# Single transposes between the matmuls of three projections in a two-layer graph attention kernel

## The chip, the cores and the metric

The kernel runs on one core of a Trainium2 chip. The metric is device time in microseconds (us) from launch to the last output, lower is better. Engines are named as in the profile: PE (TensorE matmul), PEld (its weight loads, which overlap the matmuls), DVE (VectorE), ACT (ScalarE), POOL (GpSimd), SP (SyncE, which issues the DMAs). PSUM is the memory that PE writes, SBUF the one it reads.

## The reference

For each of B = 128 graphs of N = 128 nodes with D = 512 features, two graph attention layers follow each other, each with a residual and a normalisation. Cut to what matters:

```python
def gat(x, mask, W, a_src, a_dst, bias, concat):
    xl = (x @ W).reshape(B, N, H, F)
    e = leaky_relu(asrc[:, :, None, :] + adst[:, None, :, :], 0.2)
    attn = softmax(where(mask, e, -1e9), axis=1)
    out = einsum('bsdh,bshf->bdhf', attn, xl)
    return (concat or mean over heads)(out) + bias
h = elu(gat(x, mask, W1, ..., concat=True))      # 4 heads x 256
h = gat(h, mask, W2, ..., concat=False)          # 1024 -> 512
x = layernorm(x + h)
# second layer, 512 -> 512, one head
Wh = x @ W
attention = softmax(where(adj > 0, leaky(s_i + s_j), -9e15), axis=1)
x = layernorm(x + leaky(attention @ Wh))
```

## The kernel before

Each graph passes through six stages, and a step of the outer loop works on one graph in each stage: step i holds the first projection of graph i (`xw1`), the first attention and the second projection of graph i-1 (`pt1`, `av1`, `ht`, `hw2`), the second attention of graph i-2 (`pt2`, `av2`), the third projection of graph i-3 (`x1t`, `xw3`) and the third attention of graph i-4 (`av3`). There are 133 steps, and all stages on PE have a graph in steps 4 to 127. Each engine has its own program; its order is the order in which its `step` is written, and the engines meet only at semaphores (names that end in `_s`).

A product in single precision is made of three matmuls, high times high, high times low and low times high (`split_matmul`, L339), so every operand is split on ACT (a copy to the high half) and DVE or POOL (the rest). The weights of the layer are the moving operand: 344 columns three times per k for `xw1` (PSUM tensor `wide`), 258 columns twice per k for `xw3` (`wide`) and `hw2` (`pair`). The stationary operand is a 128x128 block of x, x1 or h, and each matmul has its own weight load.

Four things are transposed on PE, 128x128 at a time, with the identity as the moving operand: x1 (`x1t`, L467, four blocks into `score`), the four heads of p1 (`pt1`, L385, into `score`), p2 (`pt2`, L394, one block into `wide`), and h in two halves of four (`ht`, L421, into `heads`). In each group of four the first transpose waits for the data and the last one signals.

What hangs on these signals, in each engine's own order:

- ACT, from `x1_halves` on: x1's high half (L621) after `x1t`, then `xt_halves` (L542, the high half of the next graph's x), `leaky3`, `normalise3`, `exp3`, `p3_halves`, `p1_halves` (L573, after `pt1`), `leaky2` (L601), `exp2`, `leaky_out3`, `elu_exp` twice, `xl_halves`, `root_guess`, `ht_halves` of the first half (L587).
- POOL: `xt_rest` (L975) after `xt_halves`, `residual_bias` (L967), `scores2` (L961).
- DVE: `p3_rest` (L876), `p1_rest` (L778), `negative_max` of e2 (L766), `att_xl`, `bias_xl` (L758, which reads the first projection out of `wide`), and later `ht_rest` of the first half (L795).
- PE: `av3` waits for `p3_lo_s`, `xw3` for `xl_s` of the same step because it writes `wide` again, `hw2` for `ht_hi_s` and `ht_lo_s` of the first half.

The order of PE's step before:

```python
xw1(i, r, [0]); x1t(i - 3, r - 3); xw1(i, r, [1, 2]); pt1(i - 1); xw1(i, r, [3])
av3(i - 4); av1(i - 1)
xw3(i - 3, [0, 1]); ht(i - 1, 0); xw3(i - 3, [2, 3]); pt2(i - 2); ht(i - 1, 1)
hw2(i - 1, [0, 1]); av2(i - 2); hw2(i - 1, [2, 3, 4, 5, 6, 7])
```

Of the kernel before, what the change touches and what calls it, by code (L numbers as in the profile page):

```python
# [30 lines left out]
P = 128  # L31
# [5 lines left out]
def resnorm_gat_kernel(nc, x, x_t, adj_t, w1, a_src1, a_dst1, b1, w2, a_src2, a_dst2, b2, w3, a3, out):  # L37
    B, N, D = x.shape
    H, F = a_src1.shape
    HF = H * F  # L40
    assert N == P and D % P == 0 and F == 256 and D == 512
    KT1, KT2, KT3 = D // P, HF // P, D // P
    C1 = HF + 2 * H
    C1P = C1 // 3
    C2 = D + 4
    C2P = C2 // 2
# [10 lines left out]
    with ExitStack() as ctx:  # L57
        def sb(name, shape, dt=F32):
            return ctx.enter_context(nc.sbuf_tensor(name, shape, dt))
# [4 lines left out]
        ident = sb("ident", [P, P])  # L64
        not_eye = sb("not_eye", [P, P], BF16)
        minus_one, eps = sb("minus_one", [P, 1]), sb("eps", [P, 1])
        w1_hi, w1_lo = sb("w1_hi", [P, KT1, C1], F32R), sb("w1_lo", [P, KT1, C1], F32R)
        w2_hi, w2_lo = sb("w2_hi", [P, KT2, C2], F32R), sb("w2_lo", [P, KT2, C2], F32R)
        w3_hi, w3_lo = sb("w3_hi", [P, KT3, C2], F32R), sb("w3_lo", [P, KT3, C2], F32R)
# [19 lines left out]
        p1_n = sb("p1_n", [P, H, N])  # L89
        ex, h = sb("ex", [P, HF]), sb("h", [P, HF])  # L90
# [6 lines left out]
        y2, x1 = sb("y2", [P, D]), sb("x1", [P, 2, D])  # L97
# [17 lines left out]
        heads = ctx.enter_context(nc.psum_tensor("heads", [P, 2, 512], F32))  # L115
        score = ctx.enter_context(nc.psum_tensor("score", [P, 512], F32))
# [37 lines left out]
        def live(g):  # L154
            return not isinstance(g, int) or 0 <= g < B

        def before_end(g):
            return not isinstance(g, int) or g < B

        def is_step(i, n):  # L160
            return isinstance(i, int) and i == n

        def wait(eng, s, g, per=1, short=0):
            if not isinstance(g, int) or g >= 0:
                eng.wait_ge(s, g * per + (per - short))
# [35 lines left out]
        def wait_weight(eng, us):  # L201
            eng.wait_ge(w_hi_made, us[-1] + 1)
            eng.wait_ge(w_lo_made, us[-1] + 1)
            eng.wait_ge(wa_hi_made, parts[us[0]][0][0])
            eng.wait_ge(wa_lo_made, parts[us[0]][0][0])
# [126 lines left out]
        def _(pe):  # L332
            pe.wait_ge(consts_made, 1)

            def split_matmul(dst, k, kts, lhs, rhs):
                n = 0
                for a, b in ((0, 0), (0, 1), (1, 0)):
                    for ch, d in enumerate(dst):
                        mm = pe.matmul(d, lhs[a], rhs[b](ch), start=(k == 0 and n == 0),  # L339
                                       stop=(k == kts - 1 and n == 2), skip_group_check=True)  # L340
                    n += 1
                return mm

            def xw1(g, r, kts):

                c = r % 2
                if not live(g):
                    return

                def columns(k, chunks):  # L350
                    return split_matmul(
                        [wide[:, ch, 0:C1P] for ch in chunks], k, KT1,
                        (xt_hi[:, c, k * P:(k + 1) * P], xt_lo[:, c, k * P:(k + 1) * P]),
                        (lambda n: w1_hi[:, k, chunks[n] * C1P:(chunks[n] + 1) * C1P],
                         lambda n: w1_lo[:, k, chunks[n] * C1P:(chunks[n] + 1) * C1P]))

                if kts[0] == 0:
                    wait(pe, xt_hi_s, g)
                    wait(pe, xt_lo_s, g)
                    wait(pe, xl_s, g - 1)  # L360
                    wait(pe, wh_lo_s, g - 4)
                    wait(pe, p2_lo_s, g - 3)
                if is_step(g, 0):

                    for k in kts:
                        pe.wait_ge(w_hi_made, k + 1)
                        pe.wait_ge(w_lo_made, k + 1)
                        mm = columns(k, (0, 1))
                    if kts[-1] == KT1 - 1:
                        wait_weight(pe, PARTS1)  # L370
                        for k in range(KT1):
                            mm = columns(k, (2,))
                else:
                    for k in kts:
                        mm = columns(k, (0, 1, 2))
                if kts[-1] == KT1 - 1:
                    mm.then_inc(xw1_s, 1)

            def pt1(g):

                if live(g):
                    wait(pe, p1_n_s, g)
                    wait(pe, x1_lo_s, g - 2)
                    for k in range(H):
                        mm = pe.transpose(score[:, k * N:(k + 1) * N], p1_n[:, k, :], ident[:, :])  # L385
                    mm.then_inc(pt1_s, 1)

            def pt2(g):

                if live(g):  # L390
                    wait(pe, p2_s, g)
                    if before_end(g + 2):
                        wait(pe, xl_s, g + 2)
                    pe.transpose(wide[:, 2, 0:N], p2[:, :], ident[:, :]).then_inc(pt2_s, 1)  # L394
# [18 lines left out]
                                           skip_group_check=True)  # L413
                        mm.then_inc(av1_s, 1)

            def ht(g, half):
                if live(g):
                    wait(pe, h_s, g, 2, 1 - half)
                    for k in range(4):
                        f = half * 4 + k  # L420
                        mm = pe.transpose(heads[:, half, k * P:(k + 1) * P], h[:, f * P:(f + 1) * P], ident[:, :])  # L421
                    mm.then_inc(ht_s, 1)

            def hw2(g, kts):

# [26 lines left out]
            def av2(g):  # L452

                if live(g):
                    wait(pe, p2_hi_s, g)
                    wait(pe, p2_lo_s, g)
                    wait(pe, x2_hi_s, g)
                    wait(pe, x2_lo_s, g)
                    av_wide(score[:, :], p2_hi, p2_lo, x2_hi, x2_lo, av2_s)

            def x1t(g, r):

                c = r % 2
                if live(g):
                    wait(pe, x1_s, g)
                    for k in range(KT3):
                        mm = pe.transpose(score[:, k * P:(k + 1) * P], x1[:, c, k * P:(k + 1) * P],  # L467
                                          ident[:, :])
                    mm.then_inc(x1t_s, 1)

            def xw3(g, kts):

                if not live(g):
                    return
                if kts[0] == 0:
                    if isinstance(g, int) and g == 0:
                        wait_weight(pe, PARTS3)
                    wait(pe, x1_hi_s, g)
                    wait(pe, x1_lo_s, g)
                    if before_end(g + 3):  # L480
                        wait(pe, xl_s, g + 3)
                for k in kts:
                    mm = split_matmul(
                        [wide[:, ch, 0:C2P] for ch in range(2)], k, KT3,
                        (x1_hi[:, k * P:(k + 1) * P], x1_lo[:, k * P:(k + 1) * P]),
                        (lambda ch: w3_hi[:, k, ch * C2P:(ch + 1) * C2P],
                         lambda ch: w3_lo[:, k, ch * C2P:(ch + 1) * C2P]))
                if kts[-1] == KT3 - 1:
                    mm.then_inc(xw3_s, 1)

            def av3(g):

                if live(g):
                    wait(pe, p3_hi_s, g)
                    wait(pe, p3_lo_s, g)
                    wait(pe, wh_hi_s, g)
                    wait(pe, wh_lo_s, g)
                    if before_end(g + 2):
                        wait(pe, x2_lo_s, g + 2)
                    av_wide(pair[:, 0, :], p3_hi, p3_lo, wh_hi, wh_lo, av3_s)  # L500

            def step(i, r):
                xw1(i, r, [0])
                x1t(i - 3, r - 3)
                xw1(i, r, [1, 2])
                pt1(i - 1)
                xw1(i, r, [3])
                av3(i - 4)
                av1(i - 1)
                xw3(i - 3, [0, 1])  # L510
                ht(i - 1, 0)
                xw3(i - 3, [2, 3])
                pt2(i - 2)
                ht(i - 1, 1)
                hw2(i - 1, [0, 1])
                av2(i - 2)
                hw2(i - 1, [2, 3, 4, 5, 6, 7])

            run(pe, step)

        @block.scalar
# [542 lines left out]
```

## Time and profile before

| | |
|---|---|
| median of 3 runs | 2537.09 us (2536.65 to 2537.58) |
| the profiled execution, launch to end | 2536.96 us |
| its span, first to last instruction | 2535.2 us |
| mean granted PE clock over the span | 0.987 of full speed |
| busy: PE, PEld | 97%, 96% |
| busy: DVE, ACT, POOL | 71%, 73%, 53% |

The profiled execution lies 0.1 us below the median. PE is busy in nearly the whole span. Its busy time counts each matmul until its end, and matmuls overlap, so a row of several is shorter than their durations added up; the distance between starts tells what each adds. In the middle of the run the clock is granted in full; it is at half speed at times in the first 91 us and in the last 51 us.

### The profile page before, as it was taken

Reading aid. Unit: us, or ns where it says so; the run is one execution under the profiler, and the core shown is the slowest. Engines: PE = TensorE matmul, PEld = TensorE weight load, DVE = VectorE, ACT = ScalarE, POOL = GpSimd, SP = SyncE. Lnnn points to the kernel's source line nnn. Section 1 sums busy time; section 2 is a strip of 40 time slices with the busy share of each in tenths; the row PEclk is TensorE's granted clock in tenths of the full one; section 3 lists DMA queues with packets and bytes.
Section 4 is the critical chain, followed back from the end, with each engine's and each line's share of the span. In section 5 each row is a group of like instructions: output and inputs, shape, how many; then the busy total and the mean of one; then the engine's idle time right before and its main releaser. Section 6 shows DMA issues by size and latency. Waiting matters only on the chain.

```text
span 2535.2 us, 58516 instructions
## 1 busy us (share of the span) xinstructions
PE 2467.5 (97%) x18304; PEld 2422.2 (96%) x18304; DVE 1799.8 (71%) x4737; ACT 1839.8 (73%) x4750; POOL 1331.4 (53%) x1289
## 2 busy tenths in 40 slices
PE   4999999999999999999999999999999999999995
PEld 4999999999999999999999999999999999999994
DVE  7677777777777777777777777777777777777773
ACT  3677777777777777777777777777777777777773
POOL 3555555555555555555555555555555555555541
PEclk8999999999999999999999999999999999999996
DMA  4122222122222122222222222222222212212210
GB/s 166 54 65 69 62 70 69 62 71 69 61 71 69 62 71 69 61 71 69 62 71 65 65 69 64 68 66 65 70 62 69 70 62 70 70 61 71 69 51 26
DMA packets 138691, 171.71 MB, mean 68 GB/s; under 512 B 20752, under 2 KB 69904, under 8 KB 138384
## 3 DMA queue, kind: packets, MB, share of 16 engines
q1 hardware_dynamic: 138384, 167.97, 21.3%
q8 instruction: 149, 2.44, 0.4%
q14 instruction: 158, 1.29, 0.2%
HBM read 133.96 MB, written 33.95 MB: 66 GB/s over the span
## 4 chain that ended last, share of the span: by engine, by line
PE 95%; DVE 1%; issue 1%; DMA 1%; POOL 1%; ACT 0%; SPq 0%; POOLq 0%; DVEq 0%; ACTq 0%
PE wide L339 43%; PE pair L339 29%; PE heads L405 5%; PE heads L421 4%; PE pair L448 4%; PE score L448 3%; PE heads L411 2%; PE score L385 2%; PE score L467 2%; PE wide L394 1%; DMA rows<-att_d 0%; DVE y L741 0%; DMA w_raw<-in_w 0%; DMA att_d<-att1t 0%; DVE w_lo L724 0%
## 5 line engine op out<-in xcount | busy, mean ns | idle before, releaser
L339 PE MATMUL pair<-w_hi,ht_hi 128*128 128x258 f32 x2048 | 425.6, 289 | 1.8 <-DVE ht_lo L795 1.8
L339 PE MATMUL pair<-w_lo,ht_hi 128*128 128x258 f32 x2048 | 413.8, 283 | 0.0
L339 PE MATMUL pair<-w_hi,ht_lo 128*128 128x258 f32 x2048 | 413.0, 283 | 0.0
L1015 POOL TENSOR_TENSOR xl_lo<-xl,xl_hi 128x1024 fp32r<-128x1024 f32 x128 | 307.2, 2400 | 162.8 <-ACT xl_hi L548 162.8
L339 PE MATMUL wide<-w_hi,xt_hi 128*128 128x344 f32 x1536 | 350.8, 336 | 20.6 <-DVE w_lo L724 11.6
L339 PEld LDWEIGHTS pair<-w_hi,ht_hi 128*128 128x128 f32 x2048 | 326.4, 190 | 13.9 <-issue 2.2
L339 PE MATMUL wide<-w_lo,xt_hi 128*128 128x344 f32 x1536 | 330.0, 323 | 0.0
L339 PE MATMUL wide<-w_hi,xt_lo 128*128 128x344 f32 x1536 | 328.6, 322 | 0.0
L339 PEld LDWEIGHTS pair<-w_lo,ht_hi 128*128 128x128 f32 x2048 | 319.3, 190 | 0.0
L339 PEld LDWEIGHTS pair<-w_hi,ht_lo 128*128 128x128 f32 x2048 | 317.6, 190 | 0.0
L1000 POOL TENSOR_TENSOR y<-lr,x 128x512 f32<-128x512 f32 x128 | 164.7, 1287 | 254.6 <-ACT lr L653 254.6
L556 ACT ACTIVATE e<-z,att 128x128 f32<-128x128 f32 x512 | 164.1, 391 | 162.9 <-POOL z L1007 162.9
L954 POOL TENSOR_TENSOR p_n<-p,rden 128x512 f32<-128x512 f32 x128 | 133.4, 1042 | 267.1 <-DVE rden L772 267.1
L339 PEld LDWEIGHTS wide<-w_hi,xt_hi 128*128 128x128 f32 x1536 | 243.7, 191 | 21.6 <-issue 19.4
L339 PEld LDWEIGHTS wide<-w_lo,xt_hi 128*128 128x128 f32 x1536 | 261.3, 190 | 0.0
L339 PEld LDWEIGHTS wide<-w_hi,xt_lo 128*128 128x128 f32 x1536 | 260.8, 189 | 0.0
L795 DVE SCALAR_TENSOR_TENSOR ht_lo<-heads,ht_hi 128x512 fp32r<-128x512 f32 x256 | 177.1, 692 | 100.3 <-ACT ht_hi L587 100.0
L975 POOL TENSOR_TENSOR xt_lo<-xt,xt_hi 128x512 fp32r<-128x512 f32 x128 | 166.1, 1297 | 145.1 <-ACT xt_hi L542 145.1
L787 DVE SCALAR_TENSOR_TENSOR h<-ex,heads 128x512 f32<-128x512 f32 x256 | 174.4, 682 | 68.6 <-ACT ex L580 68.3
L339 PE MATMUL wide<-w_hi,x_hi 128*128 128x258 f32 x1024 | 219.8, 296 | 0.6 <-DVE xl L758 0.3
L1007 POOL TENSOR_TENSOR z<-rows,mask 128x512 f32<-128x512 f32 x128 | 150.5, 1176 | 116.3 <-DMA rows<-att_d 116.3
L566 ACT ACTIVATE p<-e,nmax 128x128 f32<-128x128 f32 x512 | 199.7, 391 | 14.9 <-DVE nmax L766 8.8
(113 smaller groups left out, 6335.0 us busy)
## 6 DMA issues: line engine op xcount, KB each, us to landing
xt<-in_x_t SPq DMA_DIRECT2D x128, 256.0 KB, 3.2
rows<-att_d SPq DMA_DIRECT2D x128, 256.0 KB, 3.4
x_in<-in_x SPq DMA_DIRECT2D x128, 256.0 KB, 3.7
out<-res SPq DMA_DIRECT2D x128, 256.0 KB, 2.7
rows<-att_d SPq DMA_DIRECT2D x256, 64.0 KB, 3.1
adj<-in_adj_t SPq DMA_DIRECT2D x128, 64.0 KB, 3.1
att_d<-att1t SPq DMA_DIRECT2D x512, 0.5 KB
w_raw<-in_w SPq DMA_DIRECT2D x9, 512.0 KB, 3.8
```

The lines of the kernel that those rows point to most:

```text
L339: mm = pe.matmul(d, lhs[a], rhs[b](ch), start=(k == 0 and n == 0), stop=(k == kts - 1 and n == 2), skip_group_check=True)
L405: pe.matmul(heads[:, half, (k % 2) * F:(k % 2 + 1) * F], p1_hi[:, k, :], v[:, k * F:(k + 1) * F], start=(k % 2 == 0 and n == 0), stop=Fals ...
L448: mm = pe.matmul(dst, a[:, :], b[:, :, :].rearrange("p a b -> p (a b)")[:, 0:D], start=(n == 0), stop=(n == 2), skip_group_check=True)
L556: last = act.activation(e1[:, k, :], z1[:, k, :], ACT.Prelu, bias=att1[:, H + k:H + k + 1], alpha=SLOPE)
L566: act.activation(p1[:, k, :], e1[:, k, :], ACT.Exp, bias=nmax1[:, k:k + 1], accum_out=den1[:, k:k + 1]).then_inc(p1_s, 1)
L787: dve.scalar_tensor_tensor(out=h[:, cols], in0=ex[:, cols], scalar=1.0, in1=heads[:, b, :], op0=ALU.min, op1=ALU.max).then_inc(h_s, 1)
L795: dve.scalar_tensor_tensor(out=ht_lo[:, cols], in0=heads[:, half, :], scalar=-1.0, in1=ht_hi[:, cols], op0=ALU.add, op1=ALU.subtract).then ...
L954: pool.tensor_tensor(p1_n[:, :, :], p1[:, :, :], rden1[:, :].unsqueeze(2).broadcast_to([P, H, N]), ALU.mult).then_inc(p1_n_s, 1)
L975: pool.tensor_tensor(xt_lo[:, c, :], xt[:, c, :], xt_hi[:, c, :], ALU.subtract).then_inc(xt_lo_s, 1)
L1000: pool.tensor_tensor(y3[:, :], lr3[:, :], x1[:, r % 2, :], ALU.add).then_inc(y3_s, 1)
L1007: pool.tensor_tensor(z1[:, :, :], rows1[:, :, :], mask0[:, r % RING, :].unsqueeze(1).broadcast_to([P, H, N]), ALU.add).then_inc(z1_s, 1)
L1015: pool.tensor_tensor(xl_lo[:, :], xl[:, 0:HF], xl_hi[:, :], ALU.subtract).then_inc(xl_lo_s, 1)
```

## The change

The transposes of a group are issued one at a time. `split_matmul` takes a function `turn` and calls it ahead of each of its first four matmuls. The four transposes of x1 stand so in `xw1` at k = 1, those of p1 in `xw1` at k = 3, those of h's first half in `xw3` at k = 2, and the one of p2 ahead of the fourth matmul of `xw3` at k = 3. Each first transpose has the place in PE's order that the group had; the others come later, each behind one more matmul. The transpose of p2 comes three matmuls earlier. The four of h's second half stay in a row. Waits and signals stay on the first and the last transpose of a group. Where a projection has no graph the four are issued in a row.

```diff
-            def split_matmul(dst, k, kts, lhs, rhs):
+            def split_matmul(dst, k, kts, lhs, rhs, turn=None):
                 n = 0
+                turned = 0
                 for a, b in ((0, 0), (0, 1), (1, 0)):
                     for ch, d in enumerate(dst):
+                        if turn and turned < 4:
+                            turn(turned)
+                            turned += 1
                         mm = pe.matmul(d, lhs[a], rhs[b](ch), start=(k == 0 and n == 0),
...
                 xw1(i, r, [0])
-                x1t(i - 3, r - 3)
-                xw1(i, r, [1, 2])
-                pt1(i - 1)
-                xw1(i, r, [3])
+                xw1(i, r, [1], lambda k: x1t(i - 3, r - 3, k))
+                xw1(i, r, [2])
+                xw1(i, r, [3], lambda k: pt1(i - 1, k))
                 av3(i - 4)
                 av1(i - 1)
                 xw3(i - 3, [0, 1])
-                ht(i - 1, 0)
-                xw3(i - 3, [2, 3])
-                pt2(i - 2)
-                ht(i - 1, 1)
+                xw3(i - 3, [2], lambda k: ht(i - 1, 0, k))
+                xw3(i - 3, [3], lambda k: pt2(i - 2) if k == 3 else None)
+                for k in range(4):
+                    ht(i - 1, 1, k)
```

PE's order in a step of the middle, from the first projection's k = 0 into its k = 1 (`x` is x1), before:

```order
L339 MATMUL wide<-w_hi,xt_lo 128x344 x3
L467 MATMUL score<-ident,x 128x128 [waits x1_s]
L467 MATMUL score<-ident,x 128x128 x3
L339 MATMUL wide<-w_hi,xt_hi 128x344 x3
L339 MATMUL wide<-w_lo,xt_hi 128x344 x3
```

and now:

```order
L344 MATMUL wide<-w_hi,xt_lo 128x344 x3
L479 MATMUL score<-ident,x 128x128 [waits x1_s]
L344 MATMUL wide<-w_hi,xt_hi 128x344
L479 MATMUL score<-ident,x 128x128
L344 MATMUL wide<-w_hi,xt_hi 128x344
L479 MATMUL score<-ident,x 128x128
L344 MATMUL wide<-w_hi,xt_hi 128x344
L479 MATMUL score<-ident,x 128x128
L344 MATMUL wide<-w_lo,xt_hi 128x344 x3
```

The first transpose keeps its place, the fourth now has three matmuls of 344 columns ahead of it. The four of p1 move in the same way at k = 3.

PE's order in the third projection from k = 2 to the start of the second (`h` and `p` are h and p2), before:

```order
L421 MATMUL heads<-ident,h 128x128 [waits h_s]
L421 MATMUL heads<-ident,h 128x128 x3
L339 MATMUL wide<-w_hi,x_hi 128x258 x2
L339 MATMUL wide<-w_lo,x_hi 128x258 x2
L339 MATMUL wide<-w_hi,x_lo 128x258 x2
...
L394 MATMUL wide<-ident,p 128x128 [waits xl_s,p2_s]
...
L339 MATMUL pair<-w_hi,ht_hi 128x258 [waits ht_hi_s,ht_lo_s,lr3_s,x2_lo_s]
```

and now:

```order
L433 MATMUL heads<-ident,h 128x128 [waits h_s]
L344 MATMUL wide<-w_hi,x_hi 128x258
L433 MATMUL heads<-ident,h 128x128
L344 MATMUL wide<-w_hi,x_hi 128x258
L433 MATMUL heads<-ident,h 128x128
L344 MATMUL wide<-w_lo,x_hi 128x258
L433 MATMUL heads<-ident,h 128x128
L344 MATMUL wide<-w_lo,x_hi 128x258
...
L406 MATMUL wide<-ident,p 128x128 [waits xl_s,p2_s]
...
L344 MATMUL pair<-w_hi,ht_hi 128x258 [waits ht_hi_s,ht_lo_s,lr3_s,x2_lo_s]
```

The fourth transpose of h's first half stands three matmuls of 258 columns later, that is three matmuls nearer to `hw2`, whose first matmul waits for what ACT and DVE make of it.

## Rows read from the trace of the kernel before

**Rows 1.** The page, part 1: busy time, share of the span, instructions.

```profile
PE 2467.5 (97%) x18304; PEld 2422.2 (96%) x18304; DVE 1799.8 (71%) x4737; ACT 1839.8 (73%) x4750; POOL 1331.4 (53%) x1289
```

**Rows 2.** Longest pieces of the chain that ended last: start, duration, what.

```profile
212.34 4.34 PE pair L339 x36
231.42 4.34 PE pair L339 x36
```

**Rows 3.** Timeline at x1's transposes: start, duration, engine, line, what, count.

```profile
1210.28 0.51 PEld L339 LDWEIGHTS wide<-w_hi,xt_lo 128*128 128x128 f32 x3
1210.75 0.52 PEld L467 LDWEIGHTS score<-ident,x 128*128 128x128 f32 x4
1210.91 0.60 PE L467 MATMUL score<-ident,x 128*128 128x128 f32 x4
1211.24 0.46 PEld L339 LDWEIGHTS wide<-w_hi,xt_hi 128*128 128x128 f32 x3
1211.67 0.50 PEld L339 LDWEIGHTS wide<-w_lo,xt_hi 128*128 128x128 f32 x3
```

**Rows 4.** Timeline at the transposes of h's first half.

```profile
1219.29 0.31 PEld L339 LDWEIGHTS wide<-w_hi,x_lo 128*128 128x128 f32 x2
1219.55 0.47 PEld L421 LDWEIGHTS heads<-ident,h 128*128 128x128 f32 x4
1219.66 0.60 PE L421 MATMUL heads<-ident,h 128*128 128x128 f32 x4
1219.98 0.30 PEld L339 LDWEIGHTS wide<-w_hi,x_hi 128*128 128x128 f32 x2
```

**Rows 5.** Timeline of ACT in that step; brackets: idle before, and who ended it.

```profile
1211.55 0.60 ACT L621 ACTIVATE x_hi<-score 128x512 fp32r<-128x512 f32 x1 [0.59 <-PE score L467]
1212.04 0.62 ACT L542 ACTIVATE xt_hi<-xt 128x512 fp32r<-128x512 f32 x1
...
1215.75 0.40 ACT L601 ACTIVATE e<-z,att 128x128 f32<-128x128 f32 x1 [0.32 <-POOL z L961]
...
1220.38 0.58 ACT L587 ACTIVATE ht_hi<-heads 128x512 fp32r<-128x512 f32 x1
```

**Rows 6.** Timeline of POOL in that step.

```profile
1212.74 1.29 POOL L975 TENSOR_TENSOR xt_lo<-xt,xt_hi 128x512 fp32r<-128x512 f32 x1 [0.94 <-ACT xt_hi L542]
1213.99 1.28 POOL L967 TENSOR_TENSOR x_b<-x_in,b_rows 128x512 f32<-128x512 f32 x1
1215.23 0.48 POOL L961 TENSOR_TENSOR z<-rows,mask 128x128 f32<-128x128 f32 x1
```

**Rows 7.** Timeline of DVE in that step.

```profile
1214.72 0.71 DVE L876 SCALAR_TENSOR_TENSOR p_lo<-p,rden,p_hi 128x128 fp32r<-128x128 f32 x1 [0.47 <-ACT p_hi L647]
...
1216.18 0.29 DVE L766 TENSOR_REDUCE nmax<-e 128x1 f32<-128x128 f32 x1
...
1216.59 1.19 DVE L758 TENSOR_TENSOR xl<-wide,b_rows 128x1032 f32<-128x1032 f32 x1
...
1220.99 0.69 DVE L795 SCALAR_TENSOR_TENSOR ht_lo<-heads,ht_hi 128x512 fp32r<-128x512 f32 x1 [0.49 <-ACT ht_hi L587]
```

**Rows 8.** Timeline of PEld: first loads of av3, xw3 and hw2 in that step.

```profile
1215.90 0.19 PEld L448 LDWEIGHTS pair<-wh_hi,p_hi 128*128 128x128 f32 x1
...
1218.08 0.31 PEld L339 LDWEIGHTS wide<-w_hi,x_hi 128*128 128x128 f32 x2
...
1221.98 0.30 PEld L339 LDWEIGHTS pair<-w_hi,ht_hi 128*128 128x128 f32 x2
```

**Rows 9.** Timeline of another step, DVE's xl and the first load of xw3.

```profile
510.69 1.19 DVE L758 TENSOR_TENSOR xl<-wide,b_rows 128x1032 f32<-128x1032 f32 x1
...
511.99 0.30 PEld L339 LDWEIGHTS wide<-w_hi,x_hi 128*128 128x128 f32 x2 [0.26 <-issue]
```

**Rows 10.** Timeline of a third step, DVE's ht_lo and the first load of hw2.

```profile
2061.05 0.69 DVE L795 SCALAR_TENSOR_TENSOR ht_lo<-heads,ht_hi 128x512 fp32r<-128x512 f32 x1 [0.77 <-ACT ht_hi L587]
...
2061.86 0.30 PEld L339 LDWEIGHTS pair<-w_hi,ht_hi 128*128 128x128 f32 x2
```

**Rows 11.** Timeline of a fourth step, DVE's p_lo of p3 and the first load of av3.

```profile
241.32 0.61 DVE L876 SCALAR_TENSOR_TENSOR p_lo<-p,rden,p_hi 128x128 fp32r<-128x128 f32 x1 [0.47 <-ACT p_hi L647]
...
242.01 0.19 PEld L448 LDWEIGHTS pair<-wh_hi,p_hi 128*128 128x128 f32 x1
```

More of the change, by code:

```diff
@@ L342, in split_matmul, with xw1, columns @@
                 return mm
-            def xw1(g, r, kts):
+            def xw1(g, r, kts, turn=None):
                 c = r % 2
                 if not live(g):
+                    if turn:
+                        for k in range(4):
+                            turn(k)
                     return
-                def columns(k, chunks):
+                def columns(k, chunks, turn=None):
                     return split_matmul(
@@ L354, in columns @@
                         (lambda n: w1_hi[:, k, chunks[n] * C1P:(chunks[n] + 1) * C1P],
-                         lambda n: w1_lo[:, k, chunks[n] * C1P:(chunks[n] + 1) * C1P]))
+                         lambda n: w1_lo[:, k, chunks[n] * C1P:(chunks[n] + 1) * C1P]), turn)
                 if kts[0] == 0:
@@ L363, in xw1 @@
                 if is_step(g, 0):
+                    if turn:
+                        for k in range(4):
+                            turn(k)
                     for k in kts:
@@ L374, in xw1, with pt1 @@
                     for k in kts:
-                        mm = columns(k, (0, 1, 2))
+                        mm = columns(k, (0, 1, 2), turn)
                 if kts[-1] == KT1 - 1:
                     mm.then_inc(xw1_s, 1)
-            def pt1(g):
+            def pt1(g, k):
                 if live(g):
[L382 to L386, printed above, removed]
+                    if k == 0:
+                        wait(pe, p1_n_s, g)
+                        wait(pe, x1_lo_s, g - 2)
+                    mm = pe.transpose(score[:, k * N:(k + 1) * N], p1_n[:, k, :], ident[:, :])
+                    if k == H - 1:
+                        mm.then_inc(pt1_s, 1)
             def pt2(g):
@@ L414, in av1, with ht @@
                         mm.then_inc(av1_s, 1)
-            def ht(g, half):
+            def ht(g, half, k):
                 if live(g):
[L418 to L422, printed above, removed]
+                    if k == 0:
+                        wait(pe, h_s, g, 2, 1 - half)
+                    f = half * 4 + k
+                    mm = pe.transpose(heads[:, half, k * P:(k + 1) * P], h[:, f * P:(f + 1) * P], ident[:, :])
+                    if k == 3:
+                        mm.then_inc(ht_s, 1)
             def hw2(g, kts):
@@ L459, in av2, with x1t, xw3 @@
                     av_wide(score[:, :], p2_hi, p2_lo, x2_hi, x2_lo, av2_s)
-            def x1t(g, r):
-                c = r % 2
+            def x1t(g, r, k):
                 if live(g):
[L465 to L471, printed above, removed]
+                    if k == 0:
+                        wait(pe, x1_s, g)
+                    mm = pe.transpose(score[:, k * P:(k + 1) * P], x1[:, r % 2, k * P:(k + 1) * P], ident[:, :])
+                    if k == KT3 - 1:
+                        mm.then_inc(x1t_s, 1)
+            def xw3(g, kts, turn=None):
                 if not live(g):
+                    if turn:
+                        for k in range(4):
+                            turn(k)
                     return
@@ L486, in xw3 @@
                         (lambda ch: w3_hi[:, k, ch * C2P:(ch + 1) * C2P],
-                         lambda ch: w3_lo[:, k, ch * C2P:(ch + 1) * C2P]))
+                         lambda ch: w3_lo[:, k, ch * C2P:(ch + 1) * C2P]), turn)
                 if kts[-1] == KT3 - 1:
@@ L510, in step @@
                 xw3(i - 3, [0, 1])
-                ht(i - 1, 0)
-                xw3(i - 3, [2, 3])
-                pt2(i - 2)
-                ht(i - 1, 1)
+                xw3(i - 3, [2], lambda k: ht(i - 1, 0, k))
+                xw3(i - 3, [3], lambda k: pt2(i - 2) if k == 3 else None)
+                for k in range(4):
+                    ht(i - 1, 1, k)
                 hw2(i - 1, [0, 1])
```

## Prediction

> **What bounds the kernel now.** First the page's busy shares: PE 97%, the others at most 73% [rows 1]. Then the chain that ended last: its longest pieces are runs of 36 matmuls of `hw2` that start 19.08 us apart [rows 2]. That is the period of a step, and a run of 36 takes 4.34 us, 0.1206 us for each matmul of 258 columns. PE alone sets the pace in the middle. Then the timeline of one step, read for two questions: what a transpose costs PE, and how long before PE needs it each product of the other engines is ready. A kernel in which PE never waits can still have each wait nearly due, and the change moves three signals later.
>
> **What a transpose costs PE.** I read the starts of the weight loads, since each load starts when the matmul ahead of it does. Three matmuls of 344 columns take 1210.75 - 1210.28 = 0.47, 0.157 each [rows 3]. From the first load of a transpose to the first load of the next matmul, 0.49 us, lie one long matmul and three transposes: (0.49 - 0.157) / 3 = 0.11 each. The next 0.43 us hold the fourth transpose and two long matmuls: 0.43 - 0.314 = 0.116. So a transpose costs 0.11 whether a transpose or a long matmul follows. By the loads it is bound by the weight load that runs beside it: the second transpose's load doesn't start in the 0.157 us of the long matmul ahead, although nothing else is being loaded for part of it. Standing singly, each transpose still has the load of the next matmul beside it, and that is not shorter. With h the same: one matmul and three transposes in 0.43 us, 0.103 to 0.109 each [rows 4].
>
> So the direct effect is near zero. Its bounds: nine places change from "transpose, transpose" to "transpose, long matmul, transpose". At x1 such a place costs 0.116 - 0.11 = 0.006 by the rows above, perhaps 0, six times for x1 and p1: 0 to 0.04 us. At h, two slots ahead of a transpose take 1219.55 - 1219.29 = 0.26 where two of 0.1206 would take 0.24 [rows 4]; with a transpose on both sides nothing may make up for it: 0 to 0.01, three times, at most 0.03. The transpose of p2 changes neighbours only, 0. The part at p1 falls into a wait (below). I take 0.04 us a step of the 0 to 0.07. Could it be below nothing? Only if loads slid ahead, the second rival.
>
> The Trainium skill, TensorE: Matmul & The Clock Gate, section on LDWEIGHTS, puts a load at its 128 columns over 1.2 GHz, 107 ns; the trace's 0.11 agrees. The same page, step-by-step section, says that PE's queue pulls weight loads ahead of matmuls in flight into a background buffer. The rows show that this reaches one matmul ahead and no further; were it more, the sum would be that of the second rival.
>
> **x1's fourth transpose ends 0.47 us later.** Three long matmuls, 3 x 0.157 = 0.47, now stand ahead of it. ACT was idle for 0.59 us and starts x1's high half at 1211.55, when the fourth transpose ended at 1210.91 + 0.60 = 1211.51 [rows 3, 5]. So ACT starts 0.47 later. What follows has no slack to take it up. ACT goes straight on to `xt_halves` (1212.04 to 1212.66), which POOL has been waiting for: 1212.74, 1213.99, 1215.23 to 1215.71, three operations without a pause [rows 6]. ACT's `leaky2` was idle until POOL's z came and starts at 1215.75, ends 1216.15 [rows 5]; DVE's maximum starts at 1216.18, then the two small copies of `att_xl`, and xl from 1216.59 to 1217.78 [rows 7]. The same 0.47 us arrives at the end of xl, since `wide`, the other thing xl needs, is not later than that.
>
> PE loads for `xw3` at 1218.08 [rows 8], 0.30 us after xl's end. How much of that is reserve shows in a step where PE did wait: xl ended at 510.69 + 1.19 = 511.88, the load started at 511.99, 0.11 us later [rows 9]. Reserve 0.30 - 0.11 = 0.19. PE's own distance from transpose to `xw3` has become 0.47 shorter while the chain has not. **Wait at xw3: 0.47 - 0.19 = 0.28 us**, less the up to 0.02 by which p1's place grows, and up to 0.30 if x1's places stretch.
>
> A part of it shows already at `av3`, whose p3 comes through the same ACT order (leaky3, res, exp3, p3_hi, then DVE). DVE's p_lo ends at 1215.43, PE loads at 1215.90, 0.47 later [rows 7, 8]; in another step PE loaded 0.08 after it (241.93 to 242.01) without a pause [rows 11]. Reserve at least 0.39, delay 0.47: a wait of some 0.08 here, and then 0.20 instead of 0.28 at `xw3`. The sum stays 0.28.
>
> p1's transposes end 0.47 later too, but ACT and DVE come to p1 behind p3, which is late by as much, and `av1` needs p1 only after `av3`: nothing added.
>
> **h's first half ends 0.36 us later** (3 x 0.1206). Its four ended at 1219.66 + 0.60 = 1220.26; ACT began at 1220.38, where 0.04 after the end, as at x1, would be 1220.30 [rows 4, 5]. So 0.08 is taken up, if ACT's earlier work isn't later than PE itself. DVE's ht_lo runs 1220.99 to 1221.68, PE loads for `hw2` at 1221.98, 0.30 later [rows 7, 8]. In a step with a wait it was 2061.86 - 2061.74 = 0.12 [rows 10]. Reserve 0.18. **Wait at hw2: 0.36 - 0.08 - 0.18 = 0.10 us**; with 0.39 for the three places 0.13; with ACT a little later than now, up to 0.15; 0.07 at least. This stretch begins behind `xw3`, so the two waits add. p2's transpose comes three matmuls earlier, which nobody uses: ACT takes p2 only after h's first half.
>
> **The sum.** 0.28 + 0.10 + 0.04 = 0.42 us a step. Steps 3 to 127 have x1, xl and h together: 125 x 0.42 = 52.5 us. Before step 3 and behind step 127 other waits bound the end; I take 0 there, a microsecond or two at most. The profiled execution took 2536.96, 0.1 below the median: 2537 + 52.5 = **2590 us**. With the low ends (0.26 + 0.07 + 0) 41 us, 2578; with the high ones (0.30 + 0.15 + 0.07) 65 us, 2602.
>
> **Rivals.** (1) The signals' delay is taken up by the other engines, because an operation on the way (POOL's or DVE's, whose durations vary with what the other does: p_lo 0.71 in one step, 0.61 in another [rows 7, 11]) gets shorter at its new place, or one that I hold for waiting was not. Then only the direct term is left: 0 to 0.07 x 125, 2537 to 2546 us, about 2541. For it: DVE is idle 0.47 us ahead of p_lo. Against: every link was started by the one ahead. A half-way version, 0.2 us a step, gives 2562. (2) The other side, **faster**: a lone transpose gives PE a long matmul in whose 0.157 us its load, and the next one, run early. From 344 to 258 columns a matmul falls by 0.157 - 0.1206 = 0.036, 0.42 ns a column; at 128 columns that gives 0.066, an estimate of a transpose without a load to wait for. Thirteen transposes a step (twelve and p2's) would each save 0.044: 0.57 us, 72 us in all, 2465. This decides if the second load ahead is started before the long matmul ends, which rows 3 don't show at the first transpose. Even then the waits grow: PE reaches `xw3` earlier by five savings, 0.28 + 0.22 = 0.50, and `hw2` by two, 0.19: together 0.69, more than 0.57, so 2537 + 15 = 2552. Only with wider reserves than I read does it become 2465. (3) The waits feed each other: ACT's exp2 and leaky_out3 are late by 0.47 where PE is late by 0.28, so ex, h and ACT's root_guess come later to h's first half, and none of the 0.08 is taken up, or POOL and DVE slow each other. At 0.2 us more a step: 2615.
>
> **Chances.** The forecast with its bounds 0.80, rival 1 in full 0.05 and half-way 0.04, rival 2 at 2552 0.03 and at 2465 0.02, rival 3 0.06. Range 2562 to 2608: it takes in the bounds, the half-way case and a part of rival 3. About 0.2% (5 us) is what a measurement of this kernel can tell from no change: faster 0.02, same 0.04 (rival 1 with a small direct term), slower 0.94.
>
> **What would show it.** In the changed profile: a period of 19.5 us instead of 19.08; in the wait table PE <- DVE xl L758's line with some 25 us (or with p_lo's line beside it) and PE <- DVE ht_lo some 12, each about 125 times, though part of it may be told as issue time; ACT's idle time ahead of x1's high half longer; loads ahead of single transposes 0.11 apart. If PE has no waits and the period is 19.1, rival 1. If transposes' slots are near 0.07, rival 2. If only one of the two waits appears, the reserve of the other was misread. A wait at the first transpose of any group, which I hold for covered, would break the sum.

## The result, and the profile after

The changed kernel takes **2584.78 us** (2583.61 to 2586.41) beside 2536.87 us of the kernel before on the same chip: the ratio is 1.0189 with a 95% interval of 1.0176 to 1.0202, 47.9 us slower. The forecast was 2590 us, 2562 to 2608.

The page of the changed kernel, its span and busy shares, to be read against [rows 1]:

```profile
span 2581.8 us, 58516 instructions
PE 2508.9 (97%) x18304; PEld 2426.9 (94%) x18304; DVE 1815.1 (70%) x4737; ACT 1828.2 (71%) x4750; POOL 1329.9 (52%) x1289
```

The same number of instructions, and PE is still busy 97% of the span. PE's share would tell nobody that it waits; PEld's has fallen from 96% to 94%, and that is the first sign. The longest pieces of the chain that ended last (start, duration, what) give the period, the length of one step, against [rows 2]:

```profile
1421.83 4.34 PE pair L344 x36
1441.30 4.34 PE pair L344 x36
```

A run of 36 takes 4.34 us as before, but the runs are 19.47 us apart and not 19.08. With 125 steps of 0.39 that is 48 us, all of the difference. It is the steady step that has become longer, and the 36 matmuls in which the second projection runs without a break have no part in it.

Now one step of the changed kernel, in PEld's timeline (weight loads: start, duration, engine, line, what, count; in brackets the idle time before, where `issue` is time in which the engine waited for nothing that the profile shows), at x1's transposes, against [rows 3], and at the first loads of `av3`, `xw3` and `hw2`, against [rows 8]:

```profile
1232.42 0.14 PEld L479 LDWEIGHTS score<-ident,x 128*128 128x128 f32 x1
1232.58 0.19 PEld L344 LDWEIGHTS wide<-w_hi,xt_hi 128*128 128x128 f32 x1
1232.71 0.14 PEld L479 LDWEIGHTS score<-ident,x 128*128 128x128 f32 x1
1232.85 0.19 PEld L344 LDWEIGHTS wide<-w_hi,xt_hi 128*128 128x128 f32 x1
1232.98 0.14 PEld L479 LDWEIGHTS score<-ident,x 128*128 128x128 f32 x1
...
1237.63 0.19 PEld L461 LDWEIGHTS pair<-wh_hi,p_hi 128*128 128x128 f32 x1
...
1239.51 0.31 PEld L423 LDWEIGHTS heads<-xl_hi,p_lo 128*128 128x128 f32 x2
1240.03 0.30 PEld L344 LDWEIGHTS wide<-w_hi,x_hi 128*128 128x128 f32 x2 [0.21 <-issue]
1240.26 0.31 PEld L344 LDWEIGHTS wide<-w_lo,x_hi 128*128 128x128 f32 x2
...
1241.49 0.14 PEld L433 LDWEIGHTS heads<-ident,h 128*128 128x128 f32 x1
...
1243.49 0.47 PEld L433 LDWEIGHTS heads<-ident,h 128*128 128x128 f32 x4
1244.04 0.30 PEld L344 LDWEIGHTS pair<-w_hi,ht_hi 128*128 128x128 f32 x2
1244.27 0.31 PEld L344 LDWEIGHTS pair<-w_lo,ht_hi 128*128 128x128 f32 x2
```

The same two stretches of the kernel before, where nothing waits:

```profile
1217.84 0.30 PEld L411 LDWEIGHTS heads<-xl_hi,p_lo 128*128 128x128 f32 x2
...
1218.32 0.31 PEld L339 LDWEIGHTS wide<-w_lo,x_hi 128*128 128x128 f32 x2
...
1221.54 0.47 PEld L421 LDWEIGHTS heads<-ident,h 128*128 128x128 f32 x4
...
1222.22 0.31 PEld L339 LDWEIGHTS pair<-w_lo,ht_hi 128*128 128x128 f32 x2
```

Across the start of `xw3` the distance has grown from 1218.32 - 1217.84 = 0.48 to 1240.26 - 1239.51 = 0.75 us, by 0.27. Across the start of `hw2` it has grown from 1222.22 - 1221.54 = 0.68 to 1244.27 - 1243.49 = 0.78, by 0.10. The two make 0.37 of the 0.39. The medians over the middle steps say the same: the first load of `xw3` comes 0.290 us later in the step (8.704 to 8.994), the stretch from there to the first load of `hw2` is 0.100 longer (3.903 to 4.003), and the rest 0.004 shorter. The transposes themselves don't appear in it: a lone one and the long matmul behind it take 1232.98 - 1232.71 = 0.27 us, which is the 0.11 and 0.157 they took before.

The other engines in that step, ACT and then DVE, against [rows 5] and [rows 7]:

```profile
1233.69 0.60 ACT L635 ACTIVATE x_hi<-score 128x512 fp32r<-128x512 f32 x1 [1.05 <-PE score L479]
1234.19 0.62 ACT L556 ACTIVATE xt_hi<-xt 128x512 fp32r<-128x512 f32 x1
...
1242.60 0.60 ACT L601 ACTIVATE ht_hi<-heads 128x512 fp32r<-128x512 f32 x1
```

```profile
1238.73 1.19 DVE L772 TENSOR_TENSOR xl<-wide,b_rows 128x1032 f32<-128x1032 f32 x1
...
1243.23 0.69 DVE L809 SCALAR_TENSOR_TENSOR ht_lo<-heads,ht_hi 128x512 fp32r<-128x512 f32 x1 [0.69 <-ACT ht_hi L601]
```

Measure from the load of the first transpose, which has kept its place. ACT began x1's high half 1211.55 - 1210.75 = 0.80 us after it, now 1233.69 - 1232.42 = 1.27: 0.47 later. xl ended 1217.78 - 1210.75 = 7.03 us after it, now 1239.92 - 1232.42 = 7.50: again 0.47. Nothing on the way took any of it up. The load of `xw3` follows the end of xl by 1240.03 - 1239.92 = 0.11 us, as in the one step of the kernel before that was shown with a wait [rows 9]; in the middle of the changed kernel it does so in every step. For h: ACT began 1220.38 - 1219.55 = 0.83 after the first load, now 1242.60 - 1241.49 = 1.11, 0.28 later, and `hw2` loads 0.12 us after ht_lo's end at 1243.92 [rows 10].

The table of PE's waits hardly shows this. Its row for xl in the changed kernel (waited for: us in total, times, longest):

```profile
PE wide L344 <- DVE xl L772: 4.7, 7, 3.0
```

A matmul's busy time runs until its end, 0.28 us and more after its start, so a wait of that size lies under the matmul ahead. It shows only as a later start of the matmul, and as idle time of PEld, which has a row of its own in the table of all engines' waits. That row before, and then in the changed kernel:

```profile
PEld wide L339 <- issue: 20.7, 7, 9.7
```

```profile
PEld wide L344 <- issue: 46.3, 125, 9.1
```

The wait stands there 118 times more often and 25.6 us longer in total, 0.22 us each, although under no releaser's name.

### The profile page after: what moved, and what is told of

It reads as the page before. It is cut to its first block, busy times and chain, and to the rows that moved or that the text cites. A ratio compares the mean times of both kernels' runs of the same rounds, so it can differ in the third digit from the quotient of the medians.

```text
span 2581.8 us, 58516 instructions
## 1 busy us (share of the span) xinstructions
PE 2508.9 (97%) x18304; PEld 2426.9 (94%) x18304; DVE 1815.1 (70%) x4737; ACT 1828.2 (71%) x4750; POOL 1329.9 (52%) x1289
## 4 chain that ended last, share of the span: by engine, by line
PE 52%; issue 27%; POOL 15%; ACT 3%; DVE 2%; DMA 1%; POOLq 0%; SPq 0%; ACTq 0%; DVEq 0%
PE wide L344 24%; PE pair L344 16%; POOL xl_lo L1029 5%; PE heads L417 3%; POOL p_n L968 2%; PE heads L433 2%; PE pair L461 2%; PE score L461 2%; POOL mask L1002 2%; PE heads L423 1%; PE score L396 1%; PE score L479 1%; POOL z L975 1%; ACT lr L667 1%; POOL x_b L981 1%
## 5 line engine op out<-in xcount | busy, mean ns | idle before, releaser
L344 PE MATMUL wide<-w_hi,xt_hi 128*128 128x344 f32 x1536 | 408.3, 365 | 21.1 <-DVE w_lo L738 11.4
L344 PE MATMUL wide<-w_lo,xt_hi 128*128 128x344 f32 x1536 | 348.9, 335 | 0.0
L344 PEld LDWEIGHTS wide<-w_hi,xt_hi 128*128 128x128 f32 x1536 | 272.1, 191 | 26.6 <-issue 19.6
L344 PEld LDWEIGHTS wide<-w_lo,xt_hi 128*128 128x128 f32 x1536 | 248.1, 190 | 0.1
L344 PE MATMUL wide<-w_hi,x_hi 128*128 128x258 f32 x1024 | 242.5, 315 | 5.2 <-DVE xl L772 1.7
L344 PE MATMUL wide<-w_lo,x_hi 128*128 128x258 f32 x1024 | 247.0, 316 | 0.0
L601 ACT ACTIVATE ht_hi<-heads 128x512 fp32r<-128x512 f32 x256 | 153.4, 599 | 81.3 <-PE heads L433 69.4
```

Source lines behind the costliest of these rows:

```text
L601: act.activation(ht_hi[:, half * 512:(half + 1) * 512], heads[:, half, :], ACT.Copy, bias=-1.0).then_inc(ht_hi_s, 1)
```

## The experiments

Two theories. **A, late signals:** a transpose that stands later signals later. The work behind the signal keeps its length, and PE has less work left between the signal and the place where it needs the result. The reserve is the time by which the result used to be ready before PE needed it. PE waits for as long as the delay exceeds the reserve. **B, lone transposes:** a transpose between long matmuls costs PE more than one in a row; to explain the whole, 0.386 / 9 = 0.043 us for each of the nine places. In each experiment the period is the median distance between the first loads of `xw1` in successive steps; it was 19.080 us before and 19.466 in the changed kernel. The median leaves out a few longer steps, so a difference of a microsecond or two in the whole can't be read from it. In the edits `at(places, one)` issues transpose k ahead of the matmul whose number stands at k in `places`.

### Only x1's transposes singly

```diff
-                xw1(i, r, [0])
-                x1t(i - 3, r - 3)
-                xw1(i, r, [1, 2])
+                xw1(i, r, [0])
+                xw1(i, r, [1], at([0, 1, 2, 3], x1_))
+                xw1(i, r, [2])
```

> Only x1's four transposes stand singly, the others are as before. Theory A (a late signal eats the reserve of a wait): x1's fourth transpose ends 0.47 us later, xw3 waits some 0.27 us a step as in the changed kernel (250 ns of it seen at xw3, the rest at av3), hw2 doesn't wait: period 19.08 + 0.27 + at most 0.01 = 19.35, time 2537 + 125 x 0.27 = 2571 us. Theory B (a lone transpose costs PE itself more, in all of the 9 places that became single, 0.386 / 9 = 0.043 each): 3 x 0.043 x 125 = 16, 2553 us, and no wait at xw3.

Measured: 2570.43 us, ratio 1.0136 (1.0121 to 1.0151), 33.8 us slower, period 19.367. The timelines of DVE and PEld:

```profile
1232.22 1.19 DVE L789 TENSOR_TENSOR xl<-wide,b_rows 128x1032 f32<-128x1032 f32 x1
```

```profile
1233.52 0.30 PEld L344 LDWEIGHTS wide<-w_hi,x_hi 128*128 128x128 f32 x2 [0.20 <-issue]
```

The load stands 1233.52 - 1233.41 = 0.11 us behind xl's end. Theory A is right here in size and place; theory B's 2553 us lies far outside the interval.

### Only p1's transposes singly

```diff
-                pt1(i - 1)
-                xw1(i, r, [3])
+                xw1(i, r, [3], at([0, 1, 2, 3], p1_))
```

> Only p1's four transposes stand singly. The prediction held that they add nothing beside x1's. Alone, theory A says: ACT's p1_hi starts 0.47 us later, DVE's p1_lo (ends at 6.78 in the step before) ends 0.47 later and stands ahead of the maximum of e2 and of xl in DVE's order, so xl ends up to 0.46 later and xw3 waits for it as well, 0.26 to 0.28 a step: 2571 us, with no wait at av3. So x1 alone, p1 alone and both together would each cost about the same. Theory B: 3 x 0.043 x 125 = 16, 2553 us. If p1's delay is taken up: 2537 to 2539.

Measured: 2553.55 us, ratio 1.0068 (1.0053 to 1.0083), 16.9 us slower, period 19.233. By its time alone this is theory B's number. The profile decides, ACT first, then DVE, then PEld:

```profile
1222.41 0.60 ACT L604 ACTIVATE p_hi<-score 128x512 fp32r<-128x512 f32 x1 [0.63 <-PE score L396]
1222.90 0.39 ACT L632 ACTIVATE e<-z,att 128x128 f32<-128x128 f32 x1
```

```profile
1223.04 0.69 DVE L809 TENSOR_TENSOR p_lo<-score,p_hi 128x512 fp32r<-128x512 f32 x1 [0.52 <-ACT p_hi L604]
1223.65 0.28 DVE L797 TENSOR_REDUCE nmax<-e 128x1 f32<-128x128 f32 x1
...
1224.04 1.19 DVE L789 TENSOR_TENSOR xl<-wide,b_rows 128x1032 f32<-128x1032 f32 x1
```

```profile
1225.35 0.30 PEld L344 LDWEIGHTS wide<-w_hi,x_hi 128*128 128x128 f32 x2
```

xl ends at 1225.23 and `xw3` loads 0.12 later: PE waits, as A says, but for less than the 0.26 to 0.28 us that I expected. In the kernel before, p1_lo started 6.09 us after the first load of its step at 1209.37:

```profile
1215.46 0.69 DVE L778 TENSOR_TENSOR p_lo<-score,p_hi 128x512 fp32r<-128x512 f32 x1
```

Here it starts 6.57 us after the first load of the step (1223.04, the first load at 1216.47), 0.48 later. The maximum of e2 behind it is only 0.37 later: in the kernel before it started 1216.18 - 1215.46 = 0.72 after p1_lo [rows 7], since it waited for ACT's e; here it is 1223.65 - 1223.04 = 0.61 after. So 0.11 was taken up there, 0.35 reached xl, and less the reserve of 0.19 that makes 0.16; this step is 0.153 longer than before. My expectation had overlooked this slack of 0.11. The steps of this kernel have two lengths, 19.200 and 19.233 us, about as often, so that the time grew by 16.9 / 125 = 0.135 a step.

### Only h's first half singly

```diff
-                ht(i - 1, 0)
-                xw3(i - 3, [2, 3])
+                xw3(i - 3, [2], at([0, 1, 2, 3], h_))
+                xw3(i - 3, [3])
```

> Only the four transposes of h's first half stand singly. Theory A: hw2 waits 0.10 to 0.11 us a step, none at xw3, plus 0.01 for the places: 2537 + 125 x 0.12 = 2552 us, bounds 2549 to 2555. Theory B: 2553 as well, but without a wait at hw2 (the first load of hw2 0.11 behind the load ahead of it, not 0.22).

Measured: 2547.13 us, ratio 1.0041 (1.0027 to 1.0056), 10.5 us slower, period 19.160. DVE and PEld:

```profile
1224.71 0.69 DVE L826 SCALAR_TENSOR_TENSOR ht_lo<-heads,ht_hi 128x512 fp32r<-128x512 f32 x1 [0.80 <-ACT ht_hi L618]
```

```profile
1225.51 0.30 PEld L344 LDWEIGHTS pair<-w_hi,ht_hi 128*128 128x128 f32 x2
```

The wait is there: the load stands 0.11 us behind ht_lo's end, in every step of the middle. The time lies under the bounds I had written, 2549 to 2555. By the medians over the middle steps, the stretch from the first load of `xw3` to that of `hw2` grew from 3.903 to 4.025 us, by 0.12, but the stretch ahead of it became 0.026 shorter (8.704 to 8.678) and the one behind it 0.016 (6.473 to 6.457), together 0.08. The edit touched neither of these; why PE runs through them a little faster stays open.

### Rows of four, but three matmuls later

The experiment that separates the two theories best: the last transpose of a row stands where the change has it, and none of the twelve stands singly.

```diff
-                xw1(i, r, [1], lambda k: x1t(i - 3, r - 3, k))
+                xw1(i, r, [1], at([3, 3, 3, 3], x1_))
...
-                xw1(i, r, [3], lambda k: pt1(i - 1, k))
+                xw1(i, r, [3], at([3, 3, 3, 3], p1_))
...
-                xw3(i - 3, [2], lambda k: ht(i - 1, 0, k))
+                xw3(i - 3, [2], at([3, 3, 3, 3], h_))
```

> All groups of four stay in a row, but the rows of x1, p1 and h's first half stand ahead of the fourth matmul of their k, so the last transpose has the same place in PE's order as in the changed kernel and none of the twelve stands singly; p2's is where the change puts it. Theory A: the signals are as late, the same waits: 2584 us, at most 2 less for the 9 places. Theory B: nothing stands singly, 2537 us.

Measured: 2582.51 us, ratio 1.0184 (1.0169 to 1.0199), period 19.466, that of the changed kernel. 45.8 of the 47.9 us are there although none of the twelve stands alone. Theory B had said 2537 us.

### All singly, but three matmuls earlier

```diff
-                xw1(i, r, [0])
-                xw1(i, r, [1], lambda k: x1t(i - 3, r - 3, k))
+                xw1(i, r, [0], at([6, 7, 8], x1_))
+                x1_(3)
+                xw1(i, r, [1])
```

p1 and h's first half in the same way.

> All twelve transposes of x1, p1 and h's first half stand singly as in the changed kernel, but three matmuls earlier: the first three ahead of the last three matmuls of the k before, the fourth where the row stood. So the signals are where they were in the kernel before. p2's as in the change. Theory A (late signals): no waits, period 19.08 + 0 to 0.02, 2537 to 2539 us. Theory B (lone transposes cost PE): as the changed kernel, 2585. If h's half isn't ready three matmuls earlier (its end is 0.46 ahead of the first load now, 0.36 of it is used), a wait of 0.01 to 0.02 at its first transpose.

Measured: 2538.77 us, ratio 1.0008 (0.9999 to 1.0018), period 19.087. The lone transposes, with their signals on time, cost 0.007 us a step by the period and 2.1 us, 0.017 a step, by the time; the interval takes in 1, so this can't be told from no cost. From the start of the step to the first load of `av3`, where x1's and p1's stand, the median step has become 0.020 longer (6.527 to 6.547 us), and the rest of it 0.013 shorter.

### x1's row one matmul later

```diff
-                xw1(i, r, [1], lambda k: x1t(i - 3, r - 3, k))
+                xw1(i, r, [1], at([1, 1, 1, 1], x1_))
```

Everything else is as in the kernel before.

> The kernel before with x1's row of four one long matmul later: its signal is 0.157 us later, less than the reserve of 0.19 at xw3. Theory A: no wait in the steady steps, 2537 to 2538 us. If there is no such threshold and a delay costs what it is long minus nothing: 125 x 0.157 = 20, 2556. Scaled down from x1 alone (33.8 us for 0.47): 11, 2548.

Measured: 2536.6 us, ratio 1.0001 (0.9992 to 1.001). A delay of 0.157 us is free. There is a threshold, and it lies above 0.157: the load of `xw3` stands at 0.126 us behind xl's end by the median, where 0.297 was usual and 0.115 is the least.

### x1's transposes ahead of every second matmul

```diff
-                xw1(i, r, [1], lambda k: x1t(i - 3, r - 3, k))
+                xw1(i, r, [1], at([0, 2, 4, 6], x1_))
```

> x1's transposes ahead of the first, third, fifth and seventh matmul of k = 1: the last ends 6 x 0.157 = 0.94 us later, the rest is as before. Theory A (delay minus a reserve of 0.19): a wait of 0.75 us a step, 125 x 0.75 = 94, 2631 us (2625 to 2640). If the cost is in proportion to the delay: 2 x 33.8, 2604. If it is the lone places: as x1 alone, 2570.

Measured: 2628.72 us, ratio 1.0368 (1.0351 to 1.0386), 92.1 us slower, period 19.833: 0.753 more than before. Delay 0.94 less 0.19 is 0.75. Most of the wait, 0.49 us of it, now comes at `av3`, whose p3 goes through the same order on ACT, and the rest at `xw3`:

```profile
1259.21 0.19 PEld L461 LDWEIGHTS pair<-wh_hi,p_hi 128*128 128x128 f32 x1 [0.50 <-issue]
...
1261.61 0.30 PEld L344 LDWEIGHTS wide<-w_hi,x_hi 128*128 128x128 f32 x2 [0.20 <-issue]
```

With 0, 0.157, 0.47 and 0.94 us of delay the period grew by 0, 0 (it was 0.013 shorter), 0.287 and 0.753: a straight line of slope one that starts at 0.19.

### x1 and p1 singly

```diff
-                x1t(i - 3, r - 3)
-                xw1(i, r, [1, 2])
-                pt1(i - 1)
-                xw1(i, r, [3])
+                xw1(i, r, [1], at([0, 1, 2, 3], x1_))
+                xw1(i, r, [2])
+                xw1(i, r, [3], at([0, 1, 2, 3], p1_))
```

> x1's and p1's transposes singly, h's and p2's as before. Each alone costs time (33.8 and 16.9 us). Theory A: both delays reach xl by ways that run side by side, so the larger counts: 2571 us, and with h's 10.5 the 2582 to 2585 of the changed kernel. If they add: 2536.7 + 50.7 = 2587.

Measured: 2571.43 us, ratio 1.0144 (1.0129 to 1.0159). With x1 alone it was 2570.43, with p1 alone 2553.55: the larger of the two counts and they don't add. Both delays reach xl, by ways that run side by side.

### x1 singly, and two operations of ACT exchanged

While ACT waits for x1's transposes, the high half of the next graph's x, the operation behind, could already be made. From the kernel with x1 alone:

```diff
+                xt_halves(i + 1, r + 1)
                 x1_halves(i - 3)
                 if is_step(i, 3):
                     attention_hi(PARTS3)
-                xt_halves(i + 1, r + 1)
```

> x1's transposes singly as in e1 (2570), and on ACT the high half of the next graph's x (xt_halves) ahead of x1's high half, in the idle time in which ACT waited for x1's transposes. Theory A: the delay reached xw3 and av3 only through ACT's order behind x1's high half. Now xt_hi is done when x1's last transpose ends, and the rest of ACT's row starts one operation (0.5 us) sooner, which makes up for the 0.47: no wait at xw3, 2537 to 2539 us. If the delay goes another way (through DVE's x1_lo, or POOL and the transposes themselves), it stays at about 2570.

Measured: 2538.45 us, ratio 1.001 (1.0 to 1.0019), period 19.087. ACT and DVE:

```profile
1211.77 0.62 ACT L573 ACTIVATE xt_hi<-xt 128x512 fp32r<-128x512 f32 x1
...
1212.95 0.60 ACT L652 ACTIVATE x_hi<-score 128x512 fp32r<-128x512 f32 x1 [0.56 <-PE score L479]
```

```profile
1217.40 1.19 DVE L789 TENSOR_TENSOR xl<-wide,b_rows 128x1032 f32<-128x1032 f32 x1
```

x1's high half still starts late, 2.66 us into the step (its first load is at 1210.29), but `xt_hi` is done and xl ends at 8.30, as early as in the kernel before (8.41). It is 2.5 us above the kernel before on the same chip, so 31 of 33.8 us are gone by an exchange on an engine that is 73% busy. This shows that the delay travelled through ACT's order behind x1's high half. The exchange lets everything behind go ahead, p3 as well as POOL's row, and so doesn't tell by which of the two the delay reached xl. The timeline with x1 alone does, ACT and then DVE:

```profile
1231.38 0.40 ACT L632 ACTIVATE e<-z,att 128x128 f32<-128x128 f32 x1 [0.58 <-POOL z L992]
```

```profile
1231.81 0.29 DVE L797 TENSOR_REDUCE nmax<-e 128x1 f32<-128x128 f32 x1 [0.15 <-ACT e L632]
```

ACT was idle until POOL's z came, and DVE, done with p3_lo and p1_lo, until ACT's e came. The way to xl was `xt_halves`, POOL's three operations, `leaky2`, the maximum, as the prediction has it.

### The changed kernel with the same exchange

```diff
+                xt_halves(i + 1, r + 1)
                 x1_halves(i - 3)
...
-                xt_halves(i + 1, r + 1)
```

> The changed kernel with the same swap on ACT. x1's way to xl is then clear, p1's (p1_hi, p1_lo, maximum, xl: 0.15 us a step when alone) and h's (0.11 at hw2) are left: 2536.7 + 16.9 + 10.5 = 2564 us, 2562 to 2569. If the swap does nothing here: 2585.

Measured: 2570.1 us, ratio 1.0135 (1.012 to 1.015), period 19.366: 34.2 us over the kernel before, where the change was 47.9 over it, so some 14 us better than the change, but 7 us more than the 27.4 that I expected, and above the 2569 with which I had bounded it. The two waits are both there, at `xw3` through p1 (DVE xl ends at 1232.91, PE loads 0.12 later) and at `hw2` (ht_lo ends at 1236.92, PE loads 0.12 later):

```profile
1231.72 1.19 DVE L772 TENSOR_TENSOR xl<-wide,b_rows 128x1032 f32<-128x1032 f32 x1
...
1236.23 0.69 DVE L809 SCALAR_TENSOR_TENSOR ht_lo<-heads,ht_hi 128x512 fp32r<-128x512 f32 x1 [0.71 <-ACT ht_hi L601]
```

```profile
1233.03 0.30 PEld L344 LDWEIGHTS wide<-w_hi,x_hi 128*128 128x128 f32 x2
...
1237.04 0.30 PEld L344 LDWEIGHTS pair<-w_hi,ht_hi 128*128 128x128 f32 x2
```

The period grew by 0.286, where p1 alone had 0.153 and h alone 0.080. The waits themselves add up. By the medians, the stretch up to the first load of `xw3` grew by 0.171 us (p1 alone: 0.159), the one from there to the first load of `hw2` by 0.114 (h alone: 0.122). What is missing in my sum is what each alone had won in stretches that its edit didn't touch: 0.042 with h, as said above, and 0.016 with p1 between `xw3` and `hw2`. I had added the two times and with them these gains, which this kernel doesn't have.

No version beat the kernel before. PE had no wait there in a typical step, and the edits here only move work.

## Why the prediction was right, point by point

- **PE sets the pace, and the period of 19.08 grows.** Right: 19.466, forecast 19.5.
- **A transpose costs 0.11 us wherever it stands.** Right. A pair of a lone transpose and a long matmul takes 0.27 us, 0.11 more than the 0.157 of a long one. **The size of the direct term was the largest error:** I took 0.04 us a step of the 0 to 0.07, read from differences of 0.006 and 0.01 between single slots. All twelve singly with early signals measured 0.007 by the period and 0.017 by the time, so 5 us were forecast and 1 to 2 found, and in the changed kernel the growth at `xw3` and `hw2` leaves nothing for it. That is most of the distance from 2590 to 2585. The six places at x1 and p1 took 0.020 together, where 0.006 each would make 0.04, and the rest of the step gave 0.013 of it back. What one place costs isn't what the step pays.
- **x1's delay of 0.47 reaches xl whole.** Right: 0.47 at ACT, 0.47 at xl's end, and the exchange on ACT took it away. The reserve of 0.19 was right: free at 0.157, slope one above.
- **Wait at `xw3` 0.28, 0.08 of it at `av3`.** The sum was right (period +0.287 with x1 alone). The split was not: at `av3` the load comes late by 0.07, but the load three places further on only by 0.014 (medians), since a load beside a long matmul has time to spare; the start of `xw3` carries 0.27 of it.
- **p1 adds nothing.** Right beside x1 (2571.43 against 2570.43 us). The reason I gave, that DVE comes to p1 behind p3, was too narrow: alone it costs 16.9 us, because p1_lo stands ahead of xl in DVE's order. It is hidden by the larger delay and is not harmless.
- **Wait at `hw2` 0.10.** Right: 0.10 by the starts of the loads, and ACT took up 0.08 of 0.36 as forecast (0.28 late). Alone it was worth 10.5 us where 125 x 0.10 is 12.5, for the gain elsewhere in the step that is described above.
- **p2's transpose is free.** No run moved it alone. It stood at its new place in the run with all singly and early, which took 2.1 us more than the kernel before with everything in it.
- **Rivals.** That the delay is taken up: no, 0.47 arrives at xl. That PE gains from long matmuls ahead: no, a lone transpose adds 0.11 and not 0.066 to the long matmul beside it. That the waits feed each other: no, the two make up the growth of the period as forecast.
- **What the profile would show.** I expected the wait table to name DVE's xl with some 25 us in 125 times, or to tell it as issue time. PE's row for xl has 4.7 us in 7 times; PEld's issue time grew by 25.6 us and stands there 125 times. The row for ht_lo, where I expected some 12 us, has 1.8 us before as after. I also expected loads 0.11 apart at single transposes. At x1 they are 0.13 to 0.14 apart behind the first, transpose and long matmul alike; a pair takes the same 0.27.

The Trainium skill, TensorE: Matmul & The Clock Gate, step-by-step section, has PE's queue pull weight loads ahead of matmuls in flight. In the changed kernel, as in the kernel before, no load of the middle steps starts before the matmul directly ahead of it has started. The loads run one ahead and no more, and a long matmul in front gave a transpose no gain. Whether it is the weight load that makes a transpose 0.11 us long, as the prediction holds, or the transpose itself, no run here separates; neither theory hangs on it.

## What to carry to other kernels

A pipelined kernel in which the busiest engine never waits can still have every wait nearly due: before moving work on it, measure for each signal the reserve (from the product's end to its use, less the smallest such distance in the trace), and charge a delay at slope one above that. The two delays that met at one product here didn't add, so an edit that looks free beside another may cost when that one is repaired. If a signal must come later, see what the receiving engine has queued behind it that doesn't depend on it, and put that ahead: here one exchange was worth 31 us with x1's transposes alone, and 14 us in the whole change, where p1's and h's delays were left.

## What was not expected of the hardware

- The smallest distance from the end of a DVE operation to the weight load that waited for it was 0.11 to 0.12 us wherever PE waited, at `xw3` and at `hw2`; ahead of `av3` it went down to 0.07.
- In the chain that ended last of the changed kernel, "issue" appears with 27% and POOL with 15%, by engine and then by line:

```profile
PE 52%; issue 27%; POOL 15%; ACT 3%; DVE 2%; DMA 1%; POOLq 0%; SPq 0%; ACTq 0%; DVEq 0%
PE wide L344 24%; PE pair L344 16%; POOL xl_lo L1029 5%; PE heads L417 3%; POOL p_n L968 2%; PE heads L433 2%; PE pair L461 2%; PE score L461 2%; POOL mask L1002 2%; PE heads L423 1%; PE score L396 1%; PE score L479 1%; POOL z L975 1%; ACT lr L667 1%; POOL x_b L981 1%
```

  POOL's `z` and `x_b`, which are on x1's way to xl, have 1% each, and xl_lo, which comes behind xl, has 5%. With waits so short, the chain was no guide here; the distances of load starts were.
- DVE's p3_lo (128x128) took 0.71 us in the kernel before, where it ran beside POOL's 512-wide sum, and 0.35 in the last experiment, in which POOL had finished that sum 0.3 us before p3_lo began (POOL's next operation, 128 wide, started 0.13 us after p3_lo's start):

```profile
1227.92 1.30 POOL L981 TENSOR_TENSOR x_b<-x_in,b_rows 128x512 f32<-128x512 f32 x1
```

```profile
1229.51 0.35 DVE L890 SCALAR_TENSOR_TENSOR p_lo<-p,rden,p_hi 128x128 fp32r<-128x128 f32 x1 [0.47 <-ACT p_hi L661]
```

  It is so in nearly all steps: in the two kernels with the exchange p3_lo hardly ever meets the sum and takes 0.35 us in some 120 of 128 steps, in all others it runs beside the sum and takes 0.7. No run moved POOL's sum alone, so that the overlap is the cause is likely but not shown.
- Stretches of PE that an edit doesn't touch run a little faster or slower with it: 0.013 us a step with x1's row one matmul later, 0.042 with h alone. With h alone it makes some 5 us in the whole, as much as was forecast for the direct term. With x1's row it would make 1.6 us, of which the time shows nothing.
